# Counting edges with one-hots in a fused graph layer: interleave, register loads and order changed

### Which function is being tuned?

```python
xn = layernorm(x)
deg = segment_sum(ones, dst);  deg_inv = 1 / max(deg, 1)
def sage(h, Ws, Wn, b):
    agg = segment_sum(h[src], dst)          # = C @ h, C[d, s] = number of edges s -> d
    return h @ Ws + (agg * deg_inv[:, None]) @ Wn + b
gnn = sage(relu(sage(xn, Ws0, Wn0, b0)), Ws1, Wn1, b1)
x = x + gnn + attention(xn) @ Wo + bo
x = x + moe(layernorm(x))
```

### What was edited?

The one-hots of a group's four chunks are stored as two pairs, the two chunks of a pair interleaved, instead of all four interleaved. The bin offsets are loaded into registers eight at a time. The first list is fetched by GpSimd as soon as it is complete, and no longer by the queue that loads the weights; its edges and the first three one-hots are made before the bias is added, the bias loads go behind the second half of the output weights, and one-hots are also made ahead across the border of the two lists. The groups are spread evenly over the twenty tiles from the first one on. The column sum moves from GpSimd to VectorE, and TensorE computes two feature tiles ahead of the degree product instead of one. Some buffers move to other addresses (left out below).

```diff
-    GBUF = 3
+    GBUF, IL, LOADS = 3, 2, 8
...
-    FIRST_CNT = [1, NT * 2]
     mixed, u = [], 0
     for m, key in enumerate(mains):
         mixed.append(key)
-        t = m // FIRST_CNT[1]
-        left = (t + 1) * MAXG - u
-        tiles_left = (t + 1) * FIRST_CNT[1] - m
-        for _ in range(-(-left // tiles_left) if m >= FIRST_CNT[0] else 0):
+        while u < (m + 1) * CU // len(mains):
             mixed.append(("cnt", u))
             u += 1
...
-        iota_n = following("iota_n", [128, TH, GC], f16, 2)
+        iota_n = following("iota_n", [128, TH, IL], f16, 2)
...
-        dst_oh = [following(f"dst_oh{b}", [128, TH, GC], f16, 2) for b in range(GBUF)]
+        dst_oh = [following(f"dst_oh{b}", [128, GC // IL * TH, IL], f16, 2) for b in range(GBUF)]
...
             for job in range(1, J_X):
-                if job == J_O + 1:
+                if job == J_O + 2:
                     sp.wait_ge(ready[slot(("at", KF - 1))], use(("at", KF - 1)) + 1)
                     sp.dma_start(bias_o[:, 0, :], bo.partition_broadcast(T)).then_inc(bias_loaded, 16)
                     sp.dma_start(bias_o[:, 1, :], b1.partition_broadcast(T)).then_inc(bias_loaded, 16)
-                    for turn in range(2):
-                        sp.wait_ge(edges_stored[turn], 16 * stored_by(0, turn))
-                    sp.dma_start(list_i[:, 0:MAXG * GC], list_of(0)).then_inc(list_loaded[0], 16)
...
+            def load_list(t):
+                for turn in range(2):
+                    pool.wait_ge(edges_stored[2 * t + turn], 16 * stored_by(t, turn))
+                pool.dma_start(list_i[:, t * MAXG * GC:(t + 1) * MAXG * GC], list_of(t)).then_inc(list_loaded[t], 16)
...
+                    if c == LW + BATCH - 1:
+                        load_list(0)
+            load_list(1)
-            for turn in range(2):
-                pool.wait_ge(edges_stored[2 + turn], 16 * stored_by(1, turn))
-            pool.wait_ge(ready[slot(("at", KF - 1))], use(("at", KF - 1)) + 1)
-            pool.dma_start(list_i[:, MAXG * GC:LC], list_of(1)).then_inc(list_loaded[1], 16)
-
-            pool.wait_ge(cnt_done, CU)
-            nc.gpsimd.tensor_tensor(col_sum[:, :], c_f[:, 0, :], c_f[:, 1, :], ALU.add)
-            for n in range(2, NT):
-                nc.gpsimd.drain()
-                nc.gpsimd.tensor_tensor(col_sum[:, :], col_sum[:, :], c_f[:, n, :], ALU.add)
-            nc.gpsimd.drain().then_inc(col_summed, 1)
...
+            by_chunk = lambda t, of: t[:, of].rearrange("p (q c) -> p q c", c=IL).unsqueeze(2)
+
             def one_hots(g):
                 b, of_group = g % GBUF, slice(g * GC, (g + 1) * GC)
-                V_.tensor_tensor(dst_oh[b][:, :, :], iota_n[:, :, :],
-                                 dst16[:, of_group].unsqueeze(1).to_broadcast([128, TH, GC]), ALU.is_equal)
-                V_.tensor_tensor(src_oh[b][:, :, :], iota_n[:, 0:128, :],
-                                 src16[:, of_group].unsqueeze(1).to_broadcast([128, 128, GC]), ALU.is_equal)
+                for oh, edge, n in ((dst_oh, dst16, TH), (src_oh, src16, 128)):
+                    per = [128, GC // IL, n, IL]
+                    V_.tensor_tensor(oh[b][:, :, :].rearrange("p (q n) c -> p q n c", n=n),
+                                     iota_n[:, 0:n, :].unsqueeze(1).to_broadcast(per),
+                                     by_chunk(edge, of_group).to_broadcast(per), ALU.is_equal)
                 V_.drain().then_inc(oh_ready, 1)
...
+            edge_list(0)
             for n in range(HK, KF):
                 attention_lo(n)
+            dve.wait_ge(ready[slot(("at", KF - 1))], use(("at", KF - 1)) + 1)
+            for g in range(GBUF):
+                one_hots(g)
...
             def add_counts(u):
                 key = ("cnt", u)
                 wait_unit(key)
-                at_bin = dve.value_load(bin_at[0:1, u:u + 1], min_val=0, max_val=(BINS - 1) * TH)
+                at_bin = bins_at[u % LOADS]
                 V_.tensor_tensor(counts[:, bass.ds(at_bin, TH)], counts[:, bass.ds(at_bin, TH)], PB(key)[:, 0:TH], ALU.add)
                 V_.drain().then_inc(free[slot(key)], 1)
-                V_.drain().then_inc(cnt_done, 1)
+
+            def load_bins(u):
+                return nc.values_load_multi_w_load_instructions(
+                    bin_at[0:1, u:min(u + LOADS, CU)], engines=(mybir.EngineType.DVE,), min_val=0, max_val=(BINS - 1) * TH)[1]
...
+                    if key[1] % LOADS == 0:
+                        bins_at = load_bins(key[1])
                     add_counts(key[1])
-                    if key[1] % MAXG + GBUF < MAXG:
+                    if key[1] + GBUF == MAXG:
+                        edge_list(1)
+                    if key[1] + GBUF < CU:
                         one_hots(key[1] + GBUF)
                     continue
...
-                if mains.index(key) in FIRST_CNT:
-                    t = FIRST_CNT.index(mains.index(key))
-                    edge_list(t)
-                    for g in range(GBUF):
-                        one_hots(t * MAXG + g)
-
+            V_.tensor_tensor(col_sum[:, :], c_f[:, 0, :], c_f[:, 1, :], ALU.add)
+            for n in range(2, NT):
+                V_.drain()
+                V_.tensor_tensor(col_sum[:, :], col_sum[:, :], c_f[:, n, :], ALU.add)
+            V_.drain().then_inc(col_summed, 1)
...
                 for c in range(GC):
-                    last = mat(PB(key)[:, 0:TH], src_oh[b][:, :, c], dst_oh[b][:, :, c], start=c == 0, stop=c == GC - 1)
+                    q, in_q = c // IL, c % IL
+                    last = mat(PB(key)[:, 0:TH], src_oh[b][:, q * 128:(q + 1) * 128, in_q], dst_oh[b][:, q * TH:(q + 1) * TH, in_q],
+                               start=c == 0, stop=c == GC - 1)
...
             itself(0)
+            itself(1)
             key = ("deg",)
             pe.wait_ge(col_summed, 1)
...
-            for n in range(1, HK):
+            for n in range(2, HK):
                 itself(n)
```

More of the change, by code:

```diff
@@ L293, in gps_layer @@
         list_v = following("list_v", [128, NP], i32, 4)
-        iota_n = following("iota_n", [128, TH, GC], f16, 2)
+        iota_n = following("iota_n", [128, TH, IL], f16, 2)
         dst16 = following("dst16", [128, LC], f16, 2)
+        list_s = following("list_s", [128, MAXG * GC], i32, 4)
+        src_oh = [following("src_oh0", [128, GC // IL * 128, IL], f16, 2)]
         assert off[0] <= RC + RCS
         off = [RC + CS]
-        dst_oh = [following(f"dst_oh{b}", [128, TH, GC], f16, 2) for b in range(GBUF)]
+        dst_oh = [following(f"dst_oh{b}", [128, GC // IL * TH, IL], f16, 2) for b in range(GBUF)]
         assert off[0] <= RC + RGS
@@ L303, in gps_layer @@
         off = [TAIL + 2 * HW * 4]
-        src_oh = [following(f"src_oh{b}", [128, 128, GC], f16, 2) for b in range(GBUF)]
-        list_i = following("list_i", [128, LC], i32, 4)
-        list_s = following("list_s", [128, MAXG * GC], i32, 4)
+        src_oh += [following(f"src_oh{b}", [128, GC // IL * 128, IL], f16, 2) for b in range(1, GBUF)]
         assert off[0] <= TAIL + 2 * TP * 4 + KF * 512
+        list_i = at("list_i", RC - LC * 4, [128, LC], i32)
+        assert RC - LC * 4 >= TAIL + 2 * TP * 4 + KF * 512 + HK * TP * 4
         deg_s = at("deg_s", TAIL + 2 * HW * 4, [T, TP], f32)
@@ L383, in gps_layer @@
         oh_ready = sem("oh_ready")
-        cnt_done, col_summed = sem("cnt_done"), sem("col_summed")
+        col_summed = sem("col_summed")
         ln_var, ln_sqrt, ln_scale, ln_done = sem("ln_var"), sem("ln_sqrt"), sem("ln_scale"), sem("ln_done")
@@ L545, in _ @@
             nc.gpsimd.memset(ctx_s[:, :, :], 0.0)
-            nc.gpsimd.iota(iota_n[:, :, :], [[1, TH], [0, GC]], base=0, channel_multiplier=0, allow_small_or_imprecise_dtypes=True)
+            nc.gpsimd.iota(iota_n[:, :, :], [[1, TH], [0, IL]], base=0, channel_multiplier=0, allow_small_or_imprecise_dtypes=True)
             nc.gpsimd.drain().then_inc(pads_set, 1)
@@ L1140, in _, with edge_list, one_hots @@
             V_.drain().then_inc(pads_set, 1)
+            def edge_list(t):
+                of_list = slice(t * MAXG * GC, (t + 1) * MAXG * GC)
+                dve.wait_ge(list_loaded[t], 16)
+                V_.tensor_scalar(list_s[:, :], list_i[:, of_list], LSH, None, ALU.arith_shift_right)
+                V_.tensor_scalar(list_i[:, of_list], list_i[:, of_list], (1 << LSH) - 1, None, ALU.bitwise_and)
+                V_.drain()
+                V_.tensor_copy(src16[:, of_list], list_s[:, :])
+                V_.tensor_copy(dst16[:, of_list], list_i[:, of_list])
+                V_.drain()
+            by_chunk = lambda t, of: t[:, of].rearrange("p (q c) -> p q c", c=IL).unsqueeze(2)
+            def one_hots(g):
+                b, of_group = g % GBUF, slice(g * GC, (g + 1) * GC)
+                for oh, edge, n in ((dst_oh, dst16, TH), (src_oh, src16, 128)):
[3 more added lines that the diff above has]
+                                     by_chunk(edge, of_group).to_broadcast(per), ALU.is_equal)
```

(6 more changed lines are left out.)

### Where does the old version spend its time?

One profiled execution on the slowest core, in us unless ns is written; L12 is line 12 of the kernel. 1 busy time (PEld: TensorE's weight loads), 2 busy tenths in 40 slices (PEclk: granted clock), 3 DMA queues, 4 the chain that ended last, 5 costly groups with the idle time before them and its releaser, 6 DMA issues.

```text
span 1241.7 us, 16867 instructions
## 1 busy us (share of the span) xinstructions
PE 1182.5 (95%) x6637; PEld 1011.6 (81%) x6637; DVE 597.8 (48%) x786; ACT 375.4 (30%) x425; POOL 239.6 (19%) x242
## 2 busy tenths in 40 slices
PE   3999999698999969999999999999999999999998
PEld 3789987455655669988788999979989989989986
DVE  7642366566666543222335352335455455455455
ACT  3324323301101112021122422225445445445440
POOL 2077777770000010000000042010000000000003
PEclk9999999888999989999999999999999999999999
DMA  6122220512111001162100443174765765765747
GB/s 227 43 95 69 69 69 1 166 42 95 34 60 68 1 1 68 69 212 90 68 1 1 152 137 103 68 271 139 268 235 173 268 232 175 269 232 175 269 160 260
DMA packets 82453, 159.28 MB, mean 128 GB/s; under 512 B 12312, under 2 KB 12584, under 8 KB 82400
## 3 DMA queue, kind: packets, MB, share of 16 engines
q1 hardware_dynamic: 65052, 127.36, 29.6%
q0 software_dynamic: 9600, 15.00, 3.7%
q10 hardware_dynamic: 7748, 16.19, 3.5%
HBM read 136.99 MB, written 21.53 MB: 128 GB/s over the span
## 4 chain that ended last, share of the span: by engine, by line
PE 64%; issue 17%; POOL 14%; DVE 2%; DVEq 1%; ACT 1%; POOLq 1%; DMA 0%; SPq 0%; ACTq 0%
PE ps L1456 21%; PE ps L1458 21%; PE ps L1457 21%; POOL edges_by_bin L561 14%; PE ps L1495 1%; ACT w_hi L657 0%; POOLq L572 0%; DVE w_lo L920 0%; PE ps L1684 0%; DVEq L972 0%; DVEq L999 0%; ACT x_s L678 0%; PE ps L1667 0%; DVEq L1074 0%; DVEq L1036 0%
## 5 line engine op out<-in xcount | busy, mean ns | idle before, releaser
L920 DVE TENSOR_TENSOR w_lo<-w_raw,w_hi 128x2048 fp32r<-128x2048 f32 x108 | 243.1, 2289 | 152.3 <-ACT w_hi L657 151.2
L657 ACT CAST w_hi<-w_raw 128x2048 fp32r<-128x2048 f32 x108 | 201.8, 1913 | 176.7 <-PE ps L1458 65.3
L561 POOL DMA_INDIRECT edges_by_bin<-list_v,list_at x157 | 169.2, 1078 | 62.5 <-issue 47.6
L1458 PE MATMUL ps<-xe_hi,w_lo 128*128 128x256 f32 x512 | 144.9, 283 | 0.0
L1457 PE MATMUL ps<-xe_lo,w_hi 128*128 128x256 f32 x512 | 144.9, 283 | 0.0
L1456 PE MATMUL ps<-xe_hi,w_hi 128*128 128x256 f32 x512 | 144.8, 283 | 0.0
L1456 PE MATMUL ps<-w_hi,xt_hi 128*128 128x512 f32 (+1 forms) x240 | 100.0, 417 | 7.4 <-DVE xt_lo L1072 2.7
L1456 PE MATMUL ps<-w_hi,he_hi 128*128 128x512 f32 x256 | 101.0, 395 | 0.0
L1457 PE MATMUL ps<-w_lo,he_hi 128*128 128x512 f32 x256 | 99.8, 390 | 0.0
L1458 PE MATMUL ps<-w_hi,he_lo 128*128 128x512 f32 x256 | 99.8, 390 | 0.0
L1456 PEld LDWEIGHTS ps<-xe_hi,w_hi 128*128 128x128 f32 x512 | 98.3, 192 | 0.3
(11 more groups left out here) (281 smaller groups left out, 2128.2 us busy)
## 6 DMA issues: line engine op xcount, KB each, us to landing
w_raw<-in_L_ffn_w SPq DMA_DIRECT2D x64, 1024.0 KB, 6.4
w_raw<-in_L_gnn_W_neigh SPq DMA_DIRECT2D x8, 1024.0 KB, 6.5
w_raw<-in_L_gnn_W_self SPq DMA_DIRECT2D x8, 1024.0 KB, 5.7
w_raw<-in_L_ffn_shared_gate_up SPq DMA_DIRECT2D x8, 1024.0 KB, 7.4
expert_rows<-y_s ACTq DMA_DIRECT2D x32, 256.0 KB, 5.4
w_raw<-in_L_mix_Wv SPq DMA_DIRECT2D x4, 1024.0 KB, 7.4
w_raw<-in_L_mix_Wk SPq DMA_DIRECT2D x4, 1024.0 KB, 6.0
w_raw<-in_L_mix_Wq SPq DMA_DIRECT2D x4, 1024.0 KB, 5.7
```

Of the source, the lines that this page charges most:

```text
L561: nc.gpsimd.indirect_dma_start(out=list_d, out_offset=bass.IndirectOffsetOnAxis(ap=list_at[0:P, c:c + 1], axis=0), in_=list_v[0:P, c:c + 1 ...
L657: copy(w_hi[b][:, s * HK:(s + 1) * HK, :], w_raw[s][:, :, :]).then_inc(hi_done, 1)
L920: V_.tensor_tensor(w_lo[b][:, k, :], w_raw[s][:, :, :], as32(w_hi[b][:, k, :]), ALU.subtract).then_inc(lo_done, 1)
L1458: return mat(out_ap, ll, rh, start=False, stop=stop)
```

### What were the times without the change?

| what | value |
|---|---|
| median of 3 runs | 1244.78 us (1243.31 to 1244.86) |
| profiled execution: its time, span of the profile | 1243.6 us, 1241.7 us |
| mean granted TensorE clock | 0.984 |
| TensorE busy | 1182.5 us (95%) |
| VectorE busy | 597.8 us (48%) |
| ScalarE busy | 375.4 us (30%) |
| GpSimd busy | 239.6 us (19%) |

### Did it help?

New time over old: 0.9712, so faster.

| | before | after |
|---|---|---|
| median | 1244.29 us (1243.24 to 1245.60, 8 runs) | 1208.32 us (1206.74 to 1210.08, 8 runs) |
| span of the profile | 1241.7 us | 1206.5 us |
| first output tile to first feature tile (mixed stage) | 227.7 to 431.4: 203.7 us | 228.1 to 408.5: 180.4 us |
| first feature tile to first aggregation | 431.4 to 472.8: 41.4 us | 408.5 to 437.4: 28.9 us |
| first aggregation to the end | 768.9 us | 769.1 us |

The ratio is 0.9712, 95% interval 0.9702 to 0.9723: 36.0 us faster. Of the 35.2 us of the spans, 23.3 lie in the mixed stage and 12.5 in the degree product behind it; the rest of the kernel takes as long as before.

What follows compares the result with a forecast made beforehand. VectorE was taken to pace the mixed stage, with TensorE slack. Gains of 29, 6, 11 and 0 us sum to 46 us, less 3 us for new waits, giving 1202 us, range 1188 to 1222.

Steps and rivals of the forecast that it cites:

- the register loads: Mixed stage, VectorE: loading eight offsets at once saves 0.64 us on each of 58 groups, less eight block loads: 29 us.
- the interleave: Mixed stage, TensorE: interleaving two chunks may halve the count matmuls, some 30 us, but counted as slack: 0 us.
- the early list: Start of the mixed stage: first list and one-hots before the tiles, output weights not queued behind the list: 6 us.
- the column sum: Degree product: sum leaves GpSimd, a second feature tile covers it; 8.2 us hole and some 3 us slow clock go: 11 us.
- The pace of the mixed stage: Between 246 and 432 us VectorE sets the pace, about 2.7 us a group, 155 of the 186 us.
- The second half: Mixed stage: TensorE has slack while VectorE paces, so halving the count matmuls counts 0 us.
- the first hole: Start of the mixed stage: 8.7 us in which TensorE did 0.24 us of work; most should close, 6 us.
- The way to the other side: Mixed stage one-hots: VectorE compares at half rate on two-element runs, costing 54 us, time about 1255 us; slower given 0.05.
- The reserve of 3 us: Three-buffer ring of the mixed stage: 3 us taken off the summed gain for new waits.

### Why the time fell by 36 us, and where the prediction held

**The main cause.** The gain has three parts of like size and a small one. With the column sum back on GpSimd and one feature tile ahead of the degree product, and nothing else undone, the changed kernel (1208.3 us) took 1220.1 us: 11.8 us. With the block loads and the pairwise interleave undone together it took 1218.7: 10.4 us. With the old distribution of the groups it took 1211.9: 3.6 us. That leaves 10.2 us of the 36.0 for the early list, the early one-hots, the earlier output weights, and the second of the two drains that used to follow each count add; this is by subtraction, as if the parts added up, and of these four none was undone by itself. The prediction said 1202 us and a range of 1188 to 1222, and the time lay in it. That is in part luck. Its sum took 29 us for the register loads, nothing for the interleave, 6 us for the early list and 11 us for the column sum, less 3; the runs give 10.4 us for the first two together, 13.8 for the early list with the spread and what was left, and 11.8. The first error is too high by 18.6 us, the second too low by 7.8, and the range was wide enough for the rest.

**The pace of the mixed stage.** The prediction said that VectorE sets the pace and that TensorE has slack, and counted 0 us for halving the count matmuls. The first half holds for the kernel before: between 239 and 409 us VectorE waited only 5.1 us for other engines. (The prediction's terms for a group add up to 2.74 us, 159 us for 58, and not 155; nothing hangs on it.) The second half is the step that failed. In the kernel before, TensorE worked 149 of those 170 us, 69.1 us of it on count matmuls over the whole stage. It was idle 20.8 us, 8.5 of them in the first hole, so at this pace of its matmuls there was no room for the 35 us that the sum took for VectorE's loads and the early list. With four chunks interleaved and the block loads kept, the kernel took 1217.3 us and TensorE was busy 121.7 of the 123 us between 247 and 370 us; with single loads and two chunks it took 1217.3 us as well, and TensorE had 16.7 us to spare there; with both undone 1218.7, where between 239 and 409 us TensorE was idle 7.5 us and VectorE waited 7.7. So the two engines had paths of almost the same length, and the stage takes the longer: on top of the rest of the change, the block loads alone and the interleave alone are worth 1.4 us each, which is hardly more than the runs scatter, and both together 10.4 us.

**The size of the register loads.** The prediction took 29 us for loading eight offsets at a time: 0.64 us saved at each of 58 groups, less eight block loads of 1 us, a figure that no row stood behind. The saving at each group is right (adds start 0.21 us after the step before instead of 0.83). But a block load holds VectorE for 3.1 us, some 2.9 us more than an add without one. So eight blocks cost 23 us instead of 8, and VectorE saves 13 to 16 us by the trace (idle ahead of the adds 49.3 us before, 33.5 after). With the loads left out altogether, counts going to constant offsets, the kernel took 1189.5 us: the block loads, with the somewhat shorter gap ahead of each add, still cost 18.9 us of the changed kernel's time.

**The first hole.** In the kernel before, TensorE did 0.24 us of work in the 8.7 us from 239 us on, until the first one-hots were made. The prediction took 6 us for making the first list and one-hots ahead of the tiles. What remains by subtraction is 10.2 us, with the spread 13.8. The hole is less than half closed: TensorE works 3.5 of the 8.7 us, because VectorE makes 4.5 us of weight split and then a block load before its first count add (at 243.9 us), and TensorE waits 4.5 us for the one-hots behind that add. With single loads and four chunks, and the rest as changed, TensorE worked 6.8 of the 8.7 us, and another 3.9 us more than in the kernel before between 247.7 and 310 us. So a part of the gain lies behind the hole. One cause that the prediction did not price is the second drain: the next one-hots start 0.60 us after an add's start instead of 0.70, some 5 us of VectorE over the stage. What it was worth in time no run shows.

**The column sum.** The prediction took 11 us: a hole of 8.2 us, in which TensorE stood until GpSimd had summed the counts, and some 3 us of slow clock behind it. With the sum on GpSimd again and one feature tile ahead, the kernel took 1220.1 us, 11.8 more. There TensorE waits 9.8 us for GpSimd. In the kernel before the granted clock in the 7.8 us behind the hole was 0.62, between its two levels of 1.2 and 2.4 GHz; against a clock of 1.00 that is 3.0 us of work not done (an estimate, 7.8 times 0.38):

```profile
448.20:456.00 7.80, 7.80 (x32) 7.06 (x33) 5.12 (x3) 0.00 (x0) 0.00 (x0) 0.62 0.00 0
```

A degree matmul took 730 ns there, against 427 ns in the changed kernel, where the engine is busy up to it and the granted clock is 1.00, the higher level. The step was right in kind and nearly in size. How much of it the other engine is worth and how much the second feature tile, no run shows.

**The way to the other side.** The prediction feared that VectorE compares at half its rate when only two elements lie side by side, which would have cost 54 us. It did not come: the one-hots took 814 and 418 ns with runs of two, and 813 and 419 with runs of four. The Trainium skill (VectorE: DVE Perf Modes, What auto-detection actually checks) ties the doubled rate of a two-source operation to 16-bit tensors with a step of one element, and names no length of run; the trace agrees in that the length made no difference.

**The reserve of 3 us** was meant for new waits in the ring of three one-hot buffers. Waits of that kind came, and larger: outside the first 8.7 us TensorE's idle time between 239 and 409 us rose from 12.3 us to 19.9. Of the 25.1 us in all, 16.1 are waits for one-hots, most of them within 6 us behind a block load. This is a part of what the faster count matmuls, 29.8 us shorter, could not turn into time.

### What carries over to other kernels?

Where two engines hand work to each other in a ring, add up both of them over the stage, with the waits that the profile calls "issue" counted as work of the engine that stands: if both come out near the stage's length, a change that shortens one of them gains next to nothing by itself, and two such changes cannot be priced one by one. Test them as a square (neither, one, the other, both): undoing one at a time here cost 9.0 us each, and the two together 10.4. And before pricing a batched register load, look for the price of one more register and not only of one load fewer.

### What did the runs show of the hardware that was not expected?

A load of eight offsets into VectorE's registers held the engine about 2.9 us and a single one 0.62 us. If the price is so much a load and so much a register, these two points give 0.3 us for each (an estimate from them): eight in a block cost 0.36 us a register, and most of a block's price is its registers and not the load.

The count matmul's pace hangs on the distance between neighbouring elements: 12 matmuls of 314 columns took 3.53 us with 16-bit operands 8 bytes apart, and 1.87 us with 4 bytes. With the four-chunk interleave put back alone, the 232 count matmuls took 68.8 us instead of 39.3, so it is the interleave that sets this. Both operands changed their step, so the runs do not say which of them; the weight loads changed little, 117 to 98 ns. The Trainium skill (SBUF — State Buffer, Specifications (TRN2)) gives lines of 16 bytes, asks for at least two hits in a line for full bandwidth, and says that each cross to a new line costs something, without a figure. Elements 8 bytes apart hit a line twice, and the matmuls still took 1.9 times as long as at 4 bytes: two hits were not enough here.
